# Block sums by shifted matmuls, batched one-hots for six blocks, and warming matmuls ahead of the first tokens

## The edit

- At the start GpSimd writes the tile of zeros first, and TensorE issues 10 matmuls on zeros before it waits for the first x.
- `route` no longer scans over the four blocks of a group and no longer adds to the running count; `place` on TensorE gets the sums over earlier blocks from three matmuls on shifted parts of `chosen`, and the other mask turns from minus "not earlier" to "earlier". The running count is made by a reduction and an addition (`sum_chosen`), after `pick`, not for the last group.
- The rank scan moves from `pick` to `norm`, and `norm` of the last group to after the counts; the weights of the last two groups are written by GpSimd in five operations each.
- The one-hot rows of the last six blocks (before: four) are made by VectorE in three operations of two blocks, and ScalarE scales the marks of these blocks.
- The third group's `place` on TensorE comes after the last group's projection; 13 matmuls on zeros come ahead of the last `place`, 9 (before: 5) ahead of the counts, 14 (before: 20) ahead of the tiles.
- The first tile map is made ahead of the later one-hots, the second behind them, and the first eight table matmuls come ahead of the last group's block sums.

```diff
-    ROUTE_STEPS = 8
-    KEEP, KEEP_BEFORE_COUNTS, KEEP_BEFORE_TILES = 4, 5, 20
+    ROUTE_STEPS = 6
+    KEEP_BEFORE_FIRST = 10
+    KEEP, KEEP_BEFORE_PLACES, KEEP_BEFORE_COUNTS, KEEP_BEFORE_TILES = 4, 13, 9, 14
+    BATCHED = 3 * UNROLL // 2
+    FIRST_BATCHED = BLOCKS - BATCHED
+    LATE = GROUPS - 2
...
+            def weigh(g):                                   # GpSimd
+                pool.wait_ge(h_stored[g - 2], 16)
+                pool.wait_ge(rank_step, g + 1)
+                half = g % 2 * UNROLL
+                for j in range(UNROLL):
+                    b = g * UNROLL + j
+                    pool.tensor_scalar(h_sb[:, half + j, D + EXPERTS:ROW], rank[:, j, :], float(TOKENS),
+                                       row_base[:, b:b + 1], ALU.mult, ALU.add).then_inc(late_weights_put, 1)
+                pool.wait_ge(normed, g + 1)
+                pool.tensor_tensor(h_sb[:, half:half + UNROLL, D:D + EXPERTS], picked[:, :, :],
+                                   recips[:, g, :].unsqueeze(2).broadcast_to([P, UNROLL, EXPERTS]),
+                                   ALU.mult).then_inc(late_weights_put, 1)
-            for b in range(BLOCKS - UNROLL):
+            for b in range(FIRST_BATCHED):
+                if b == LATE * UNROLL:
+                    weigh(LATE)
                 pool.wait_ge(rows_placed, b // UNROLL + 1)
...
+            weigh(GROUPS - 1)
...
-                link(dve.tensor_tensor_scan(flat(chosen_sum[:, :, :]), flat(reset_b[:, :, :]),
-                                            flat(chosen[:, :, :]), 0.0, ALU.mult, ALU.add))
-                dve.tensor_tensor(chosen_before[:, bass.ds(g + 1, 1), :].rearrange("p o e -> p (o e)"),
-                                  chosen_before[:, bass.ds(g, 1), :].rearrange("p o e -> p (o e)"),
-                                  chosen_sum[:, :, UNROLL - 1], ALU.add).then_inc(chosen_ready, 1)
...
+            def sum_chosen(g):
+                dve.tensor_reduce(chosen_sum[:, :], chosen[:, :, :], axis=AX_X, op=ALU.add).then_inc(chosen_summed, 1)
+                dve.wait_ge(chosen_summed, 2 * g + 1)
+                dve.tensor_tensor(chosen_before[:, g + 1, :], chosen_before[:, g, :], chosen_sum[:, :], ALU.add)\
+                    .then_inc(chosen_summed, 1)
...
             for g in range(GROUPS):
                 route(g)
                 pick(g)
-                if g + 1 == GROUPS:
-                    norm(g)
+                if g + 1 < GROUPS:
+                    sum_chosen(g)
                 place(g)
                 mark(g)
                 if g + 1 < GROUPS:
                     norm(g)
+                if g < LATE:
                     weigh(g)
...
-            weigh(GROUPS - 1)
+            norm(GROUPS - 1)
...
-            for n in range(PAIRS):
-                make_last_row_hots(n)
+            make_last_row_hots(0)
...
+            make_tile_map(0)
+            make_last_row_hots(1)
+            make_last_row_hots(2)
+            make_tile_map(1)
...
-                pe.matmul(positions, ones[:, :], chosen_sum[:, :, :], start=False, stop=False)
-                pe.matmul(positions, not_earlier[:, :], chosen[:, :, :], start=False, stop=True)\
+                for d in range(1, UNROLL):
+                    pe.matmul(positions[:, :, d:], ones[:, :], chosen[:, :, 0:UNROLL - d], start=False, stop=False,
+                              skip_group_check=True)
+                pe.matmul(positions, earlier[:, :], chosen[:, :, :], start=False, stop=True)\
                     .then_inc(positions_ready, 1)
...
+            pe.wait_ge(zeros_made, 1)
+            keep_busy(KEEP_BEFORE_FIRST, 7)
             pe.wait_ge(x_loaded[0], 16)
...
                 finish_group(g - 1)
                 dense(g)
-                if g + 1 == GROUPS:
-                    place(g - 1)
                 project_b(g)
+            place(GROUPS - 2)
             finish_group(GROUPS - 1)
...
             sum_marks(0)
+            keep_busy(KEEP_BEFORE_PLACES, 2)
             place(GROUPS - 1)
             sum_marks(1)
-            pe.wait_ge(rows_copied, PAIRS * GROUPS)
-            keep_busy(KEEP_BEFORE_COUNTS, 4)
+            keep_busy(KEEP_BEFORE_COUNTS, 2)
...
-            sum_marks(2)
             pe.wait_ge(apart_ready, 1)
             pe.matmul(starts, lower[0:PARTS, :], apart[0:PARTS, :], start=False, stop=True).then_inc(starts_ready, 1)
-            sum_marks(3)
-            for b in range(BLOCKS):
+            sum_marks(2)
...
+            for b in range(HALF):
+                add_to_table(b)
+            sum_marks(3)
+            for b in range(HALF, BLOCKS):
+                last = add_to_table(b)
             last.then_inc(table_ready, 1)
```

More of the change, by code:

```diff
@@ L76, in moe_kernel @@
     WEIGHT_PARTS = 8
-    ROUTE_STEPS = 8
-    KEEP, KEEP_BEFORE_COUNTS, KEEP_BEFORE_TILES = 4, 5, 20
-    WEIGH_STEPS = 2
+    ROUTE_STEPS = 6
[4 more added lines that the diff above has]
+    LATE = GROUPS - 2
     PLACE_STEPS = 5
@@ L121, in moe_kernel @@
             iota_row = sb_early("iota_row", [P, P])
-            not_earlier = sb_early("not_earlier", [P, P], BF16)
-            reset_b = sb_early("reset_b", [P, EXPERTS, UNROLL])
+            earlier = sb_early("earlier", [P, P], BF16)
             index_sb = sb_early("index_sb", [P, BLOCKS], I32)
@@ L142, in moe_kernel @@
             chosen_twice = sb_early("chosen_twice", [P, EXPERTS, 2, UNROLL], BF16)
-            chosen_sum = sb_early("chosen_sum", [P, EXPERTS, UNROLL], BF16)
+            chosen_sum = sb_early("chosen_sum", [P, EXPERTS])
             chosen_before = sb_early("chosen_before", [P, GROUPS + 1, EXPERTS], BF16)
@@ L173, in moe_kernel @@
             iota_rows = sb_late("iota_rows", [P, P, TOP_K], F16)
-            last_row = sb_late("last_row", [P, UNROLL, TOP_K], F16)
+            last_row = sb_late("last_row", [P, BATCHED, TOP_K], F16)
+            recips = sb_late("recips", [P, GROUPS, UNROLL])
             iota_tile = sb_late("iota_tile", [P, TILES + 1, HALF], F16)
@@ L275, in moe_kernel @@
         constants_made = sem("constants_made")
+        zeros_made = sem("zeros_made")
         x_loaded = [sem(f"x_loaded{g}") for g in range(GROUPS)]
@@ L315, in moe_kernel @@
         last_row_hots = sem("last_row_hots")
+        chosen_summed = sem("chosen_summed")
+        normed = sem("normed")
+        late_weights_put = sem("late_weights_put")
         last_marks_scaled = sem("last_marks_scaled")
@@ L352, in ew_hot @@
             return marks[:, g, 0, 0:UNROLL * PARTS * TOP_K].rearrange("p (u e k) -> p u e k", u=UNROLL, e=PARTS)
-        last_hot = row_hot[:, BLOCKS - UNROLL:, :, :].rearrange("p u k r -> p (u k r)")\
-            .rearrange("p (u r k) -> p u r k", u=UNROLL, r=P)
+        last_hot = row_hot[:, FIRST_BATCHED:, :, :].rearrange("p u k r -> p (u k r)")\
+            .rearrange("p (u r k) -> p u r k", u=BATCHED, r=P)
         def row_marks(g):
@@ L397, in store_h @@
                 sp.wait_ge(rows_copied, PAIRS * (g + 1))
-                sp.wait_ge(weights_put, 2 * (g + 1))
+                if g < LATE:
+                    sp.wait_ge(weights_put, 2 * (g + 1))
+                else:
+                    sp.wait_ge(late_weights_put, UNROLL + 1 if g == LATE else 2 * UNROLL + 2)
                 half = g % 2 * UNROLL
@@ L434, in iota @@
                                  allow_small_or_imprecise_dtypes=True)
+            pool.memset(zeros[:, :], 0.0).then_inc(zeros_made, 1)
             iota(part_index[:, :], [[1, 1]], 0, 1).then_inc(iotas_made, 1)
@@ L441, in _ @@
             pool.memset(reset_e[:, :, 0:1], 0.0).then_inc(constants_made, 1)
-            pool.memset(reset_b[:, :, 1:UNROLL], 1.0).then_inc(constants_made, 1)
-            pool.memset(reset_b[:, :, 0:1], 0.0).then_inc(constants_made, 1)
             pool.memset(chosen_before[:, 0, :], 0.0).then_inc(constants_made, 1)
@@ L470, in _ @@
             iota(empty_value[:, :], [[0, (TILES + 1) // UNROLL], [P, UNROLL]], TOKENS + 1, 1).then_inc(iotas_made, 1)
-            pool.memset(zeros[:, :], 0.0).then_inc(constants_made, 1)
             pool.wait_ge(iotas_made, 15)
-            for b in range(BLOCKS - UNROLL):
+            def weigh(g):
[13 more added lines that the diff above has]
+                    weigh(LATE)
                 pool.wait_ge(rows_placed, b // UNROLL + 1)
@@ L558, in make_row_hots @@
                 act.wait_ge(rows_placed, g + 1)
-                for b in range(g * UNROLL, (g + 1) * UNROLL):
+                for b in range(g * UNROLL, min((g + 1) * UNROLL, FIRST_BATCHED)):
                     nc.scalar.activation(square[:, b % 2, :], iota_row[:, :], ACT.Square, scale=-1.0,
@@ L615, in copy_marks, with scale_marks @@
                                      ACT.Copy).then_inc(marks_copied, 1)
[L617 to L622, removed]
+            def scale_marks(b):
+                act.wait_ge(ew_hots, b // UNROLL + 1)
+                nc.scalar.activation(ew_hot(b // UNROLL)[:, b % UNROLL], ew_hot(b // UNROLL)[:, b % UNROLL], ACT.Copy,
```

(82 more changed lines are left out.)

## The program it belongs to

```python
h = einsum('btd,od->bto', x, W) + s[idx] * ((x @ A[idx].T) @ Bm[idx].T)
logits = h2d @ gate_w.T
_, sel = top_k(sigmoid(logits), 4)
w = softmax(logits)[rows, sel]; w = w / w.sum(-1)
cw_large[rows, sel] += w;  cw_small[rows, sel // 2] += w
large = sum_e (silu(h2d @ Wg[e]) * (h2d @ Wu[e]) * cw_large[:, e]) @ Wd[e]
small = the same with cWg, cWu, cWd and cw_small
out = x + large + 0.05 * small
```

## Baseline

| what | value |
|---|---|
| time, median of 3 runs | 337.74 us (337.7 to 338.1) |
| the profiled execution's own time | 338.89 us |
| its span in the trace | 337.0 us |
| mean granted TensorE clock | 0.931 of full speed |
| TensorE busy, whole span | 286.6 us (85%) |
| VectorE / ScalarE / GpSimd busy | 221.4 / 166.0 / 212.3 us |
| first tile's transposes on TensorE | at 74.67 us |
| TensorE busy, 75 to 312 us | 224.48 of 237 us |

### One profiled run, no edit

How to read it: one execution, slowest core, us unless ns; L and a number is a source line. 1 busy time by engine, 2 the same in 40 slices (tenths; PEclk the granted TensorE clock), 3 DMA queues, 4 the chain that set the end, 5 groups by cost and what they waited for, 6 DMA issues and landing times.

```text
span 337.0 us, 7003 instructions
## 1 busy us (share of the span) xinstructions
PE 286.6 (85%) x1847; PEld 246.6 (73%) x1847; DVE 221.4 (66%) x699; ACT 166.0 (49%) x487; POOL 212.3 (63%) x293
## 2 busy tenths in 40 slices
PE   3999967889999999999999999999999999960000
PEld 1466635637888888999999999999999999950000
DVE  1467888746888887665666666666665666530894
ACT  0446546663555554455565566556655565640000
POOL 8005999065888888677777777777677777640000
PEclk9999997679999999999999999999999999995555
DMA  7998999421222232333333334333333333347998
GB/s 224 422 409 310 374 396 412 157 65 54 70 71 88 70 92 71 101 112 123 108 117 116 123 106 125 112 119 108 105 107 115 119 123 107 122 151 264 397 412 335
DMA packets 19381, 59.06 MB, mean 175 GB/s; under 512 B 4560, under 2 KB 7376, under 8 KB 19216
## 3 DMA queue, kind: packets, MB, share of 16 engines
q1 hardware_dynamic: 11040, 35.00, 27.0%
q0 software_dynamic: 7584, 23.31, 22.1%
q10 hardware_dynamic: 720, 0.30, 0.5%
HBM read 42.87 MB, written 15.73 MB: 174 GB/s over the span
## 4 chain that ended last, share of the span: by engine, by line
PE 81%; DMA 7%; DVE 7%; SPq 2%; issue 1%; ACT 0%; POOLq 0%; DVEq 0%; ACTq 0%
PE bank L1270 17%; PE bank L1286 12%; PE bank L1334 8%; PE bank L1323 8%; PE bank L1279 6%; PE bank L1246 5%; DMA y_back<-y_rows 4%; PE bank L1320 4%; PE bank L1113 3%; PE bank L1301 3%; PE bank L1101 3%; PE bank L1303 3%; PE bank L1121 2%; SPq L422 2%; PE bank L1207 2%; PE bank L1133 2%
## 5 line engine op out<-in xcount | busy, mean ns | idle before, releaser
L491 POOL DMA_INDIRECT y_rows<-y_sb,scatter_index x79 | 79.9, 1011 | 32.7 <-issue 15.3
L484 POOL DMA_INDIRECT h_tile<-h_rows,gather_table x79 | 78.1, 989 | 34.9 <-issue 19.8
L1270 PE MATMUL bank<-w_high,tileT_high 128*128 (+1 forms) x158 | 70.5, 446 | 0.0
L1286 PE MATMUL bank<-w_large_up,tileT 128*128 x252 | 62.1, 328 | 0.0
L1054 DVE COPY hiddenT<-bank 96x128 f32<-96x128 f32 (+1 forms) x79 | 24.8, 314 | 49.3 <-PE bank L1303 48.0
L663 ACT ACTIVATE hiddenT_high<-bank 128x128 fp32r<-128x128 f32 x79 | 21.9, 278 | 47.2 <-DVE hiddenT L1054 47.2
L1270 PE MATMUL bank<-w_low,tileT_high 128*128 (+1 forms) x158 | 44.5, 281 | 0.0
L1014 DVE TENSOR_TENSOR tileT_low<-tileT,tileT_high 128x256 fp32r<-128x256 f32 x79 | 33.6, 426 | 15.8 <-ACT tileT_high L657 15.8
L692 ACT ACTIVATE y_sb<-bank,h_tile 128x256 f32<-128x256 f32 x63 | 29.9, 475 | 28.2 <-PE bank L1334 28.2
L479 POOL TENSOR_SCALAR row_hot<-iota_half,slot_row,token_value 128x128 f16<-128x128 f16 x36 | 30.4, 858 | 21.0 <-DVE slot_row L874 21.0
L1286 PEld LDWEIGHTS bank<-w_large_up,tileT 128*128 128x128 f32 x252 | 38.1, 190 | 0.3 <-issue 0.2
(11 more groups left out here) (200 smaller groups left out, 595.9 us busy)
## 6 DMA issues: line engine op xcount, KB each, us to landing
y_back<-y_rows SPq DMA_DIRECT2D x16, 512.0 KB, 10.2
w_large_up<-large_up SPq DMA_DIRECT2D x8, 768.0 KB, 11.0
w_small_up<-small_up SPq DMA_DIRECT2D x1, 4096.0 KB, 15.3
w_large_down<-large_down SPq DMA_DIRECT2D x8, 512.0 KB, 11.5
h_rows<-h_sb SPq DMA_DIRECT2D x4, 640.0 KB, 6.5
xT<-x_blocks SPq DMA_DIRECT2D x4, 512.0 KB, 6.8
w_small_down<-small_down SPq DMA_DIRECT2D x8, 256.0 KB, 11.5
x_back<-x_rows SPq DMA_DIRECT2D x4, 512.0 KB, 6.3
```

The costliest lines, as they stand in the source:

```text
L484: pool.indirect_dma_start(h_tile[:, t % H_RING, :], None, h_dram[:, :], bass.IndirectOffsetOnAxis(gather_table[:, t:t + 1].bitcast(U32), 0))\
L491: pool.indirect_dma_start(y_dram[:, :], bass.IndirectOffsetOnAxis(scatter_index[:, j:j + 1].bitcast(U32), 0), y_sb[:, j, :], None).then_in ...
L1270: last = pe.matmul(out, rows[:, j, part, :], rhs(w, part), start=t < MIXED and c == 0 and n == 0, stop=c == KC - 1 and n == len(small) - 1 ...
L1286: pe.matmul(halves[:, :, 0:INTER], tileT[:, j, c, :], w_large_up[:, bass.ds(e, 1), c, :].rearrange("p o (h i) -> p (o h) i", h=2), start=c ...
```

## Expected

Only the first 75 us change, bound by TensorE to 36 us, mostly VectorE's routing to 60, then matmuls, table, gather; the tile loop is TensorE-bound. 1.3 + 1.8 + 0.5 + 1.4 = 5.0 us, taken as 4.2: 333.5 us, range 331.6 to 336.2.

## On the chip

New time over old: 0.987, so faster.

| | before | after |
|---|---|---|
| median of the runs | 337.92 us (337.7 to 340.56, 4 runs) | 334.36 us (333.87 to 334.77, 4 runs) |
| profiled execution: own time, span | 338.89, 337.0 us | 333.87, 331.9 us |
| mean granted TensorE clock | 0.931 | 0.937 |
| last group's keys (VectorE) | 57.54 us | 52.53 us |
| gather table ready to be written | 68.39 us | 65.22 us |

The ratio is 0.987, 95% interval 0.9838 to 0.9902: faster by 1.3%. The prediction was 333.5 us, with a range of 331.6 to 336.2.

A forecast was written before the change was run, and what follows sets the result against it.

The forecast's parts named there:

- The start: Ahead of the second projection: warming matmuls during the wait for x let it begin near 12.0 us, not 13.24; 1.3 us.
- The routing: VectorE's routing chain: scan and addition leave, rank scan and weights move; 1.0 us last group, 0.8 us before, 1.8 together.
- The table: Gather table: half its matmuls ahead of the last block sums, worth 1.2 us, less 0.7 of VectorE work; 0.5 net.
- The tiles: Between table and first tile: six fewer warming matmuls save 1.2 to 1.8 us unless the gather ends last; 1.4 taken.
- The deduction: GpSimd's last store, delayed by the late weights, may hold the first gather; gain taken as 4.2 us, not 5.0.
- the way to slower: 13 slow warming matmuls (5.6 us) before last positions, then late store holds gather: 338.8 us; slower by over 0.2%: 0.06.

## Afterwards

### Why the prediction was right, and where it was not

The kernel became 1.3% faster (334.36 us, ratio 0.987, interval 0.9838 to 0.9902) because the tile loop starts earlier: in the profiled executions the first tile comes 4.54 us earlier, at 70.13 us in place of 74.67. Most of this comes from VectorE's routing chain: from the keys of the second group to those of the last it takes 17.34 us in place of 20.83. The forecast time, 333.5 us, was near, but two of its four terms were wrong and cancelled, the routing too small and the table of the wrong sign, and a third was met by luck. So the sum is better than its parts.

**The start: right, 1.72 us for 1.3, of which a load gave some 0.6.** The forecast was that warming matmuls make the first projection fast and that the adapter scale then bounds the second one. So it is: the first projection took 1.96 us in place of 3.75, the scale was written at 10.20, ScalarE's scaling ended at 11.38, the second projection began at 11.52. The extra 0.4 us comes from the scale itself, which VectorE wrote 0.6 us earlier because a load landed earlier: in the kernel with only the late weights put back on VectorE, where the scale was written at 10.77 us (before: 10.82), the second projection began at 12.08, as forecast. With the ten matmuls taken out again it began at 13.82 us, though that load was earlier still.

**The routing: right in kind, 3.49 us for 1.8; the mis-sized term.** The forecast put 1.0 us on the last group, and 0.8 us on the groups before it, where a reduction and an addition were to take back most of the scan's time. Cut by VectorE's rows, each from its start to the start of the next, the 3.49 us are 1.45 us between the last group's choice and its keys, 0.65 us between the third group's, 0.88 us between marks and the next group's logits (two weight operations and a wait of 0.59 us for the last logits are gone there, the rank scan came in), and 0.51 us in operations that are the same in both kernels and ran faster here. So the last group gave 1.45 for 1.0 and the rest 2.04 for 0.8. The two new operations take 0.4 us on VectorE where the scan and the addition took 0.86, and in the last group nothing takes their place. With the scan and the addition put back alone, the stretch grew by 1.29 us, 0.94 us of it between choice and keys; with the weights of the last two groups put back on VectorE it grew by 0.92 us, 0.53 us of it where they stand. These two, 1.47 us, are shown; the rank scan's move and the gone wait were not tried alone, and why equal operations ran faster stays open. Of the last group's gain 0.75 us are rank scan, sums and reciprocal, which now stand behind the counts. They were moved, not saved: they come back in the next term.

**The table: wrong, 1.84 us lost where 0.5 were to be gained.** The forecast said that half of the table matmuls, run ahead of the last block sums, are worth 1.2 us against 0.7 us of more VectorE work. That step failed: it took TensorE for the engine that ends last there. After the faster routing VectorE is. From the pair counts to the table's end it took 8.17 us in place of 6.57, and TensorE waited 1.39 us for VectorE in it, where the rows of before show no such wait: 0.61 us for the split of the pairs (behind rank scan, sums and reciprocal, 0.71 us on VectorE, where two weight operations of 0.41 us stood before), 0.31 us for the first one-hots and 0.47 us for the first map. The other 0.2 us are the table in two halves, 1.29 and 1.48 us for 2.43: the last four matmuls wait 0.36 us for ScalarE's copy of the last sums, which the old order hides behind the first of the table. The granted clock is no part of the loss: the last block sums took 2.05 us before and after, both times mostly at half clock. With the old order put back alone, the stretch shrank to 7.5 us, so 0.7 us of its 1.6 is the new order itself; the other 0.9, the moved operations and the third one-hot operation, is read from the trace and was not tried alone. Another 0.23 us lie between the last group's keys and its marks, where VectorE's operations took 2.53 us for 2.30 (2.12 with the start's warming taken out, and the same work there).

**The tiles: 1.37 us for 1.4, by luck.** Six warming matmuls fewer were forecast to save 1.2 to 1.8 us unless the gather ends last. The gather does not: its transfers ended at 68.4 us, the transposes began at 70.13. But the saving is no fixed price. With 20 put back, and nothing else changed, the tiles started 2.65 us later. With 14, the stretch from the gather table to the first tile took 4.91 us in the profile of the changed kernel and 5.26 to 6.30 us in five kernels with another part of the change undone, against 6.28 us before with 20. The price hangs on when the granted clock rises: the same 14 matmuls took 4.50 us there and 4.85 to 5.89 us in the five others. The Trainium skill, "TensorE: Matmul & The Clock Gate", section "What's actually happening", says that the throttled state is the default, that activity releases it, and that the count of slow matmuls at a start varies between runs of one kernel. The traces agree: 0.50 and 1.00 are the two levels seen, 1.2 and 2.4 GHz, and the ten matmuls at the start took 3.62 to 4.45 us in the six kernels that have them. The forecast took a rate from one profile.

**The deduction and the way to slower.** 0.8 us were taken off the sum for a late store that might hold the first gather. It did not: the store was issued at 59.55 us and the gather was released by the gather table at 65.76. The feared case, 13 warming matmuls at the slow rate ahead of the last positions, happened in part in two of the other kernels and cost a wait of 0.44 us. Without these 13 and with 5 for 9 ahead of the counts the routing stretch took 17.49 us, as good as the same: they bring nothing here.

### What to carry to other kernels

When a change speeds up one engine's chain, ask again, for the stage behind it, which engine ends last: a reordering that hides TensorE's work behind VectorE is worth nothing once VectorE is the later one. Before a slow stretch is put down to the change, look whether it was as slow before: the last block sums took 2.05 us in both kernels. Warming matmuls pay where the engine must wait for a load anyway; ahead of a result that is about to land they are themselves what is waited for, and their price differs between executions. An operation moved behind a milestone improves that milestone; only the sum up to the next common point tells whether time was saved.

### What the runs showed of the hardware

- Some matmuls follow the clock and some do not. Block sums of 16 matmuls with 128 adjacent columns took 1.16 us at a granted clock of 1.00 and 1.92 us at 0.50 (kernel before, at 57.04 and 61.60 us). Those of blocks whose one-hots VectorE makes in batches, where the moving operand has a step of 4 elements, took 1.09 us for 8 at 1.00 and 2.05 us for 16 at a mean of 0.56 (kernel after, at 58.59 and 61.38 us), so 0.14 and 0.13 us each. The 16 table matmuls (79 columns, step of 8 elements) took 2.43 us before, in a stretch with 0.98, and 2.43 us with the old order put back, at 0.50. The step is what sets these operands apart in the kernel; no run changed it alone.
- The granted clock of the first 10 us stands as 1.00 in the windows of every run, also where the first projection takes 3.75 us for a usual 1.88. There the durations tell the rate, not the column.
- Small VectorE operations can take twice as long beside GpSimd. Kernel after, timeline, the last group's casts with GpSimd's last one-hots running:

```profile
52.66 2.33 POOL L503 TENSOR_SCALAR row_hot<-iota_half,slot_row,token_value 128x128 f16<-128x128 f16 x3
...
53.90 0.36 DVE L888 CAST key_int<-top_key 128x16 int32<-128x16 f32 x1
54.29 0.39 DVE L890 TENSOR_SCALAR key_int<-key_int 128x16 int32<-128x16 int32 x1
```

0.36 and 0.39 us; with the late weights on VectorE, and GpSimd idle at that point, 0.17 each. With the middle warming taken out they took 0.17 and 0.19 us although GpSimd was busy, so it hangs on how the instructions fall together. The Trainium skill, "GPSIMD Engine Reference", section "Key points", says that GpSimd shares its SBUF interfaces with VectorE and that VectorE instructions with two SBUF inputs or in a two-port mode contend. The slowing agrees; whether these casts run in such a mode no run here shows.
